# Layer norm of two tiles from a sum of squares and a covariance, with bias and value products moved

**Profile.** How to read it: one execution, slowest core, us unless ns; L and a number is a source line. 1 busy time by engine, 2 the same in 40 slices (tenths; PEclk the granted TensorE clock), 3 DMA queues, 4 the chain that set the end, 5 groups by cost and what they waited for, 6 DMA issues and landing times.

```text
span 176.6 us, 2899 instructions; the slowest of 8 cores (174.5 to 176.6 us)
## 1 busy us (share of the span) xinstructions
PE 161.1 (91%) x1017; PEld 139.9 (79%) x1017; DVE 129.0 (73%) x261; ACT 88.1 (50%) x156; POOL 61.9 (35%) x66
## 2 busy tenths in 40 slices
PE   7739999999999999999999999999999999998810
PEld 7637876998999888888888999998798878777710
DVE  0568598885877546287897657297998798999693
ACT  3604467547655563255584425123767974733410
POOL 2019059761344847073472335122213611000001
PEclk9985899999999999999999999999999999999995
DMA  5896778413176300999978631200000241000001
GB/s 153 150 294 174 293 203 289 132 60 119 23 242 189 146 0 0 289 236 344 330 244 254 256 133 32 89 4 2 0 0 0 90 153 59 0 0 4 0 0 61
DMA packets 9519, 22.29 MB, mean 126 GB/s; under 512 B 1568, under 2 KB 1952, under 8 KB 9504
## 3 DMA queue, kind: packets, MB, share of 16 engines
q1 hardware_dynamic: 9360, 22.04, 41.0%
q10 hardware_dynamic: 144, 0.07, 0.1%
HBM read 21.84 MB, written 0.26 MB: 125 GB/s over the span
## 4 chain that ended last, share of the span: by engine, by line
PE 69%; issue 16%; DMA 5%; DVE 5%; ACT 2%; SPq 1%; POOLq 0%; POOL 0%; DVEq 0%
PE ring L1176 13%; PE ring L1173 13%; PE ring L1172 13%; PE acc L1164 5%; PE acc L1165 5%; PE acc L1166 5%; DMA raw_gu<-mask_dram 5%; PE acc L1211 3%; PE acc L1183 2%; PE acc L1228 2%; PE ring L1189 1%; PE acc L1218 1%; DVE stats L758 1%; ACT y L584 1%; PE acc L1176 1%
## 5 line engine op out<-in xcount | busy, mean ns | idle before, releaser
L430 POOL TENSOR_TENSOR wgu_lo<-raw_gu,wgu_hi 128x512 fp32r<-128x512 f32 x18 | 29.4, 1633 | 35.8 <-ACT wgu_hi L534 35.8
L1173 PE MATMUL ring<-xT_hi,wgu_lo 128*128 128x256 f32 (+1 forms) x120 | 35.6, 318 | 0.0
L1172 PE MATMUL ring<-xT_hi,wgu_hi 128*128 128x256 f32 (+1 forms) x120 | 35.6, 318 | 0.0
L424 POOL TENSOR_TENSOR rstd<-var_eps,minus_half 128x1 f32<-128x1 f32 x19 | 11.0, 579 | 55.0 <-DVE var_eps L765 28.6
L534 ACT CAST wgu_hi<-raw_gu 128x1024 fp32r<-128x1024 f32 x21 | 21.9, 1048 | 5.2 <-DMA raw_gu<-ffn_gu_dram 5.2
L1172 PEld LDWEIGHTS ring<-xT_hi,wgu_hi 128*128 128x128 f32 x120 | 22.8, 190 | 2.1 <-ACT xT_hi L528 0.2
L1173 PEld LDWEIGHTS ring<-xT_hi,wgu_lo 128*128 128x128 f32 x120 | 22.8, 190 | 1.9
L1176 PE MATMUL ring<-xT_lo,wgu_hi 128*128 128x256 f32 (+1 forms) x120 | 23.5, 318 | 0.0
L848 DVE TENSOR_TENSOR wd_lo<-raw_d,wd_hi 128x512 fp32r<-128x512 f32 x16 | 22.6, 1416 | 0.3 <-ACT wd_hi L539 0.3
L562 ACT CAST g_hi<-prod 128x256 fp32r<-128x256 f32 (+2 forms) x17 | 8.0, 470 | 29.2 <-DVE prod L911 29.2
L828 DVE TENSOR_TENSOR wgu_lo<-raw_gu,wgu_hi 128x512 fp32r<-128x512 f32 x18 | 15.6, 869 | 9.2 <-ACT wgu_hi L534 9.2
(11 more groups left out here) (207 smaller groups left out, 341.5 us busy)
## 6 DMA issues: line engine op xcount, KB each, us to landing
raw_gu<-ffn_gu_dram SPq DMA_DIRECT2D x22, 512.0 KB, 5.1
raw_d<-ffn_d_dram SPq DMA_DIRECT2D x22, 256.0 KB, 5.3
x<-x_in_dram SPq DMA_DIRECT2D x4, 256.0 KB, 6.0
raw_gu<-mask_dram SPq DMA_DIRECT2D x4, 256.0 KB, 8.2
raw_gu<-w_mix_dram SPq DMA_DIRECT2D x4, 256.0 KB, 8.4
raw_gu<-w_qkv_dram SPq DMA_DIRECT2D x1, 768.0 KB, 4.3
bo<-b_o_dram SPq DMA_DIRECT2D x1, 256.0 KB, 3.0
raw_gu<-w_o_dram SPq DMA_DIRECT2D x1, 256.0 KB, 4.6
```

Source lines behind the costliest of these rows:

```text
L424: G.tensor_tensor(rstd[:, e:e + 1], var_eps[:, e:e + 1], minus_half[:], ALU.pow).then_inc(rstd_ready, 1)
L430: G.tensor_tensor(lo[:, 0].rearrange("p k m -> p (k m)"), raw_gu[:, r, 0:KC * P], f32(hi[:, 0].rearrange("p k m -> p (k m)")), ALU.subtrac ...
L1172: nc.tensor.matmul(dst, w[0], m[0], start=start and q == 0, stop=False)
L1173: nc.tensor.matmul(dst, w[late], m[1 - late], start=False, stop=False)
```

**Old kernel.**

| | us |
|---|---|
| time, median of 3 runs (lowest, highest) | 179.68 (177.84, 193.73) |
| profiled execution: its own time | 178.44 |
| its span (slowest core, 2) | 176.6 |
| spans of the eight cores | 174.5 to 176.6 |
| PE busy, 1017 matmuls | 161.1 (91%) |
| DVE busy, 261 instructions | 129.0 (73%) |
| ACT busy, 156 instructions | 88.1 (50%) |
| PE busy in 122.60 to 125.80 | 2.87 of 3.20 |
| PE busy in 125.80 to 130.00 | 4.20 of 4.20 |
| PE busy in 130.00 to 134.20 | 4.20 of 4.20 |
| PE busy in 134.20 to 137.75 | 3.37 of 3.55 |
| DVE busy in 125.80 to 130.00 | 4.03 of 4.20 |
| granted TensorE clock in these four stretches | 1.00 |

**Task.**

```python
x = x + layernorm(masked_linear(layernorm(x)))
x = x + layernorm(ffn0(layernorm(x)))             # silu(gate) * up, 1376 wide
x = x + layernorm(attention(layernorm(x)))        # one head of 128; qkv, softmax, out
x = x + layernorm(ffn1(layernorm(x)))             # ternary weights, int8 steps
# layernorm(x) = (x - mean) / sqrt(var + 1e-5), no gain
```

**Change tried.**

- Tile 2 of the third norm (in2): its mean comes from the means of the result and of the input x, its variance from a sum of squares about that mean, which ScalarE makes in place of the normalised y. VectorE makes y.
- Tile 3: its variance is worked out from the variances of result and input and their covariance, one tensor_tensor_reduce on VectorE of acc and the y of the norm before. VectorE makes y, as before.
- xT_low of tile 1 goes behind both y; xT_low of tiles 2 and 3 ahead of own_shift.
- bv_prod is made ahead of the transposition of tile 1; the add into bo and the halves of bo come after the scores.
- qkv(2) (values of tile 2) comes after the scores, and the transpositions of prob stand between the high and the low part of qkv(3); tile 3 is transposed ahead of the low part of qkv(1); q and k of tile 2 in the midst of the second key product. keep_warm(WARM_PROB) is left out.
- The diagonal's three products come after the high part of the output product. The table of Exp is loaded earlier on ScalarE, and q and k are transposed to banks 0 and 1 of acc.

```diff
@@ -70,7 +70,9 @@
          + [("att", 0), ("in3", 0), ("ffn1", 0)])
 NORM = {norm: e for e, norm in enumerate(NORMS)}
-SCALED = [*(("in0", t) for t in range(TT)), *(("in1", t) for t in range(TT)), ("in2", 0), ("in2", 1), ("in2", 2)]
+COUNTED = {norm: n + 1 for n, norm in enumerate(norm for norm in NORMS if norm not in (("in2", 2), ("in2", 3)))}
+
+SCALED = [*(("in0", t) for t in range(TT)), *(("in1", t) for t in range(TT)), ("in2", 0), ("in2", 1)]
 T_IN0, T_IN1, T_IN2, T_IN3 = 0, TT, 2 * TT, 3 * TT
@@ -281,7 +289,7 @@
         def qk_T(h):
-            return acc[:, 2 * h]
+            return acc[:, h]
         def kT(h):
             first = P if h == 0 else 0
@@ -641,11 +649,16 @@
             gate(NU - 2)
             gate(NU - 1)
             norm_in("in2", 0, T_IN2)
+            S.activation(act_scratch[:], minus_half[:], ACT.Exp)
             xT_high(T_IN2, 0, acc[:, 0])
             norm_in("in2", 1, T_IN2)
             xT_high(T_IN2, 1, acc[:, 1])
-            S.activation(act_scratch[:], minus_half[:], ACT.Exp)
-
+            e = NORM["in2", 2]
+            act.wait_ge(x_updated, TT + 3)
+            act.wait_ge(mean_in2_ready, 1)
+            act.wait_ge(transposed, T_IN1 + 3)
+            S.activation(y[:, 2], x[:, 2], ACT.Square, bias=mv[:, e, 0:1], scale=-1.0,
+                         accum_out=square_in2[:]).then_inc(square_in2_ready, 1)
             def qk_copy(t):
@@ -664,15 +677,12 @@
                 S.copy(v_hi[:, toks(*HALVES[h])].rearrange("p (t m) -> p t m", t=2), values(h)).then_inc(v_hi_ready, 1)
             qk_copy(0)
-            norm_in("in2", 2, T_IN2)
             xT_high(T_IN2, 2, acc[:, 2])
             qk_copy(1)
             xT_high(T_IN2, 3, acc[:, 3])
             k_high(0)
             S.activation(qT_hi[:], qk_T(0)[:, 0:P], ACT.Identity, bias=bqk[:, 0:1]).then_inc(q_hi_ready, 1)
             v_high(0)
-            act.wait_ge(bo_ready, 1)
-            S.copy(bo_hi, bo[:]).then_inc(bo_hi_ready, 1)
             k_high(1)
             gu_high(NI + 6)
             act.wait_ge(max_scaled, 1)
@@ -680,6 +690,8 @@
                 c = toks(*HALVES[h])
                 S.activation(prob[:, c], score_bank(h)[:, 0:2 * P], ACT.Exp, bias=neg_max[:], scale=ATT_SCALE,
                              accum_out=row_sum[:, h:h + 1]).then_inc(exp_done, 1)
+            act.wait_ge(bo_ready, 1)
+            S.copy(bo_hi, bo[:]).then_inc(bo_hi_ready, 1)
             v_high(1)
             for h in range(2):
                 act.wait_ge(prob_transposed, h + 1)
@@ -965,6 +977,51 @@
                 for g in SPLITS_AT.get(u, ()):
                     up_down_low(g)
+            e = NORM["in1", 3]
+            V.tensor_scalar(cov_scale[:], var_eps[:, e:e + 1], rstd[:, e:e + 1], 2.0 / D,
+                            ALU.mult, ALU.mult).then_inc(cov_scale_ready, 1)
+
+            def mean_in2(t):
+
+                e_m, e_x, e = NORM["ffn0", t], NORM["in1", t], NORM["in2", t]
+                dve.wait_ge(rstd_ready, roots(e_m))
+                V.tensor_scalar(mv[:, e, 0:1], mv[:, e_m, 0:1], rstd[:, e_m:e_m + 1], mv[:, e_x, 0:1],
+                                ALU.mult, ALU.add).then_inc(mean_in2_ready, 1)
+
+            def residual_mean(t):
+
+                residual("ffn0", t, acc[:, t])
+                mean_in2(t)
+
+            def covariance():
+
+                dve.wait_ge(cov_scale_ready, 1)
+                V.tensor_tensor_reduce(out=prod[:, 1], in0=acc[:, 3], in1=y[:, 3], scale=cov_scale[:], scalar=0.0,
+                                       op0=ALU.mult, op1=ALU.add, accum_out=cov_in2[:]).then_inc(cov_in2_ready, 1)
+
+            def var_of_squares():
+
+                e = NORM["in2", 2]
+                dve.wait_ge(square_in2_ready, 1)
+                V.tensor_scalar(var_eps[:, e:e + 1], square_in2[:], 1.0 / D, EPS, ALU.mult, ALU.add).then_inc(var_ready, 1)
+
+            def var_of_sum():
+
+                e_m, e_x, e = NORM["ffn0", 3], NORM["in1", 3], NORM["in2", 3]
+                dve.wait_ge(cov_in2_ready, 1)
+                dve.wait_ge(rstd_ready, roots(e_m))
+                V.tensor_scalar(slope_in2[:], mv[:, e_m, 1:2], rstd[:, e_m:e_m + 1], cov_in2[:],
+                                ALU.mult, ALU.add).then_inc(slope_in2_ready, 1)
+                dve.wait_ge(slope_in2_ready, 1)
+                V.tensor_scalar(var_eps[:, e:e + 1], slope_in2[:], rstd[:, e_m:e_m + 1], var_eps[:, e_x:e_x + 1],
+                                ALU.mult, ALU.add).then_inc(var_ready, 1)
+
+            def norm_in2(t):
+
+                dve.wait_ge(x_updated, TT + t + 1)
+                dve.wait_ge(mean_in2_ready, t - 1)
+                norm_in("in2", t, T_IN2)
+
             dve.wait_ge(x_shifted, 1)
             result_norms("ffn0", A_FFN0, HALVES[0])
             residual("ffn0", 0, acc[:, 0])
@@ -980,17 +1037,16 @@
             result_norm("ffn0", A_FFN0, 2)
             in_shift("in2", 1)
             xT_low(T_IN2, 0, acc[:, 0])
-            result_norm("ffn0", A_FFN0, 3, meanwhile=lambda: residual("ffn0", 2, acc[:, 2]))
-            dve.wait_ge(x_updated, TT + 3)
-            norm("in2", 2, x[:, 2])
-            residual("ffn0", 3, acc[:, 3])
-            in_shift("in2", 2)
-            dve.wait_ge(x_updated, TT + 4)
-            norm("in2", 3, x[:, 3])
+            result_norm("ffn0", A_FFN0, 3, meanwhile=lambda: residual_mean(2))
+            covariance()
+            var_of_squares()
+            var_of_sum()
+            residual_mean(3)
+            norm_in2(2)
+            norm_in2(3)
             xT_low(T_IN2, 1, acc[:, 1])
-            norm_in("in2", 3, T_IN2)
-            dve.wait_ge(bv_prod, 1)
-            V.tensor_tensor(bo[:], bo[:], ring[:, 3], ALU.add).then_inc(bo_ready, 1)
+            xT_low(T_IN2, 2, acc[:, 2])
+            xT_low(T_IN2, 3, acc[:, 3])
             def k_low(h):
@@ -1010,10 +1066,8 @@
                 dve.wait_ge(scored, h + 1)
                 V.reduce_max(row_max[:, h:h + 1], score_bank(h)[:, 0:2 * P], AX).then_inc(maxed, 1)
-            xT_low(T_IN2, 2, acc[:, 2])
             own_shift("ffn0")
             V.tensor_scalar(neg_mean[:], mv[:, NORM["in2", 0], 0:1], -1.0, None, ALU.mult).then_inc(neg_mean_ready, 1)
-            xT_low(T_IN2, 3, acc[:, 3])
             dve.wait_ge(q_hi_ready, 1)
             k_low(0)
             V.scalar_tensor_tensor(out=qT_lo[:], in0=qk_T(0)[:, 0:P], scalar=bqk[:, 0:1], in1=f32(qT_hi[:]),
@@ -1028,8 +1082,8 @@
             dve.wait_ge(maxed, 2)
             V.tensor_scalar(neg_max[:], row_max[:, 1:2], row_max[:, 0:1], -ATT_SCALE, ALU.max, ALU.mult
                             ).then_inc(max_scaled, 1)
-            dve.wait_ge(bo_hi_ready, 1)
-            V.tensor_tensor(bo_lo, bo[:], f32(bo_hi), ALU.subtract).then_inc(bo_lo_ready, 1)
+            dve.wait_ge(bv_prod, 1)
+            V.tensor_tensor(bo[:], bo[:], ring[:, 3], ALU.add).then_inc(bo_ready, 1)
             dve.wait_ge(exp_done, 2)
             V.tensor_scalar(row_total[:], row_sum[:, 0:1], row_sum[:, 1:2], None, ALU.add).then_inc(summed, 1)
             v_low(1)
@@ -1043,6 +1097,8 @@
                                    op0=ALU.mult, op1=ALU.subtract).then_inc(diag_lo_ready, 1)
             V.tensor_scalar(eps_total[:], row_total[:], row_total[:], EPS,
                             ALU.mult, ALU.mult).then_inc(eps_scaled, 1)
+            dve.wait_ge(bo_hi_ready, 1)
+            V.tensor_tensor(bo_lo, bo[:], f32(bo_hi), ALU.subtract).then_inc(bo_lo_ready, 1)
             dve.wait_ge(oT_hi_ready, 1)
             V.tensor_tensor(oT_lo[:], acc[:, 3, 0:P], f32(oT_hi[:]), ALU.subtract).then_inc(oT_lo_ready, 1)
             up_low(NI + 7)
@@ -1312,8 +1368,11 @@
             transpose_tile(T_IN2, 0, acc[:, 0])
             for u in (b1, b2):
                 down_tile(u, 3)
+            pe.wait_ge(attw_lo_ready, KC)
+            pe.wait_ge(prod_ready, NU)
+            pe.wait_ge(bv_lo_ready, 1)
+            matmuls(ring[:, 3], [((oT_hi[:], oT_lo[:]), (wo(wide_hi), wo(wide_lo)))]).then_inc(bv_prod, 1)
             transpose_tile(T_IN2, 1, acc[:, 1])
-
             def qkv(t, a, before_low=lambda: None):
@@ -1335,10 +1394,14 @@
             def key_1():
+                def wait_low():
+                    transpose_qk((2,)).then_inc(qk_transposed, 1)
+                    pe.wait_ge(xT_lo_ready, T_IN2 + TT)
+
                 pe.wait_ge(xT_hi_ready, T_IN2 + TT)
-                pe.wait_ge(xT_lo_ready, T_IN2 + 3)
+                pe.wait_ge(xT_lo_ready, T_IN2 + 2)
                 matmuls_late(kT(1), [((wk(wide_hi, k), wk(wide_lo, k)), xT(k, toks(*HALVES[1]))) for k in range(KC)],
-                             1, lambda: pe.wait_ge(xT_lo_ready, T_IN2 + TT)).then_inc(k1_prod, 1)
+                             1, wait_low).then_inc(k1_prod, 1)
             def score(h):
                 c = toks(*HALVES[h])
@@ -1346,33 +1409,29 @@
                 matmuls_late(score_bank(h)[:, 0:2 * P], [((qT_hi[:], qT_lo[:]), (kT_hi[:, c], kT_lo[:, c]))],
```

(52 more changed lines are left out.)

**Estimate beforehand.** TensorE was taken to bound the kernel up to the attention output. Terms summing to 2.3 to 2.7 us slower, taken at a little less over a level of 178.8 us, gave 180.8 us, 8 times in 10 between 178.0 and 183.0.

**Outcome.** Slower: a run takes 2.0% more time than it did.

| | before | changed |
|---|---|---|
| time, median of 4 executions (us) | 179.53 | 184.64 |
| lowest, highest (us) | 177.84, 193.73 | 181.72, 186.63 |
| ratio, changed to before (95% interval) | | 1.0198 (1.0133 to 1.0263) |

The kernel became slower, outside the predicted range.

A forecast was written before the change was run, and what follows sets the result against it.

The forecast's parts named there:

- TensorE bounds the stretch: From the first feed-forward product's end to the attention output, TensorE is busy for all 8.4 us, 125.8 to 134.2.
- Both normalised tiles come within half a microsecond of where they were: Third norm: y of tile 2 at about 129.9 instead of 129.5 us, of tile 3 at 130.4 instead of 130.8.
- The high half of tile 3 comes late: Behind tile 1's late low half (130.4 us, before 129.54); second key product at about 132.5, as before, after a second wait.
- the sum: All the terms up to the attention output together: 2.3 to 2.7 us slower, including the bias product moved forward (0.7 us).
- Key and query are handed over behind eight key products: Ahead of the scores: kT_hi at about 133.7 instead of 132.07 us, scores at 135.2 instead of 134.26; 1.0 us lost.
- The value products queue up behind the scores: Tile 2's twelve (some 1.4 us) and tile 3's delay the product with the values to about 140.3 from 138.01, 2.3 late.
- The bias products behind the output's high ones: At the attention output: the bias products, now behind the output's high products, add up to 0.4 us.
- every wait counts: In the stretch up to the attention output, every wait the new order puts in front of busy TensorE costs time.
- The opposite case: Value products fill the softmax's wait, tile 3 comes earlier, warming is gone: the kernel ends 1 us sooner, at 177.8 us.

**Why the prediction was wrong.**

I forecast 180.8 us, 2.0 over the kernel before, within 178.0 to 183.0; the changed kernel took 184.64. It became slower for two reasons. An undisturbed core takes 3.3 us longer from the last feed-forward statistics to those of the attention output (19.4 instead of 16.1 us), because TensorE's products, and with them the bias sum and the low halves, were put in another order: the new order with the old statistics costs 3.5 us. And the idle time that this order leaves on TensorE lets its clock fall to half on some cores: for some 13 us on the profiled core 7, which needed 184.9 us where undisturbed cores needed 177.7 to 180.7. With small matmuls put into the idle time, and nothing else changed, the kernel took 181.95 us in the median, and all four executions lay within 0.2 us, against 178.79 for the kernel before. Of the changed kernel's own four executions, the two with no core under a mean clock of 0.96 took 181.72 and 183.03 us and the two with such cores 186.26 and 186.63.

The points of the prediction:

- TensorE bounds the stretch, and each wait put in front of it counts. Right: behind the stretch nothing moved (35.3 us to the end on undisturbed cores, as before).
- Both normalised tiles come within half a microsecond of where they were, and TensorE waits 0.6 us for tile 2. The places were right (0.15 us later and 0.42 us earlier); the wait was only 0.2 us. With the new statistics alone the stretch grew by 0.8 us and the kernel took 178.98 us, no measurable difference; 0.36 us of this was a wait that the transpositions of tile 3, moved ahead, no longer filled. Within the new order the new statistics save 0.2 us. What VectorE was freed of brought little: its covariance takes 0.74 us, against 0.68 us for the statistics it replaces, and the residual of tile 3 comes ahead of both normalisations.
- The high half of tile 3 comes late, and the second key product starts where it did, after a wait. It waited 0.84 us and started 0.27 us late, which the sum lacks.
- Key and query are handed over behind eight key products, so the scores come 1.0 us late. Right in kind: they came 1.3 us late. With the handover put back ahead of the key products the stretch was 1.0 us shorter.
- The value products queue up behind the scores, and the product with the values comes 2.3 us late in all. It came 2.95 us late. With the value products of tile 2 alone moved behind the scores, in the kernel before, it came 1.26 us late although the scores came 0.5 us early, and the stretch grew by 1.23 us.
- The bias products behind the output's high ones add up to 0.4 us. They added 0.36 us alone and 0.33 us in the changed kernel.
- The sum, 2.3 to 2.7 us, was mis-sized by 0.6 us or more: 0.4 in the way up to the scores and 0.3 from there to the product with the values. I then took less than it for the forecast, with no row that called for that; the runs call for more.
- The step that failed is what is missing behind "every wait counts": I counted the waits as time and not as idle time of TensorE with a consequence. The profile before shows a granted clock of 1.00 throughout this stretch with TensorE busy for 4.98 of 5 us; in the changed kernel it is busy for 3.40 of 5.50 us there, and on core 7 the fall comes 2.4 us later. Of the 32 core executions of the changed kernel 4 had a mean clock under 0.96, of 32 with the new order alone 10 (186.49 us, ratio 1.043), of 32 with the waits filled none, of 80 with the new statistics alone none, of 104 of the kernel before none (an earlier execution of it, of 193.73 us, has no clocks on record). In executions, some core was under 0.96 in 2 of 4, 4 of 4 and, with the waits filled, 0 of 4. With eight cores and the slowest as the metric, one such core in a run is enough. This, with the 1.3 us by which the forecast was short on undisturbed cores (2.0 against 3.3), is why the upper end of the range, 183.0 us, was too low: the two executions without such a core took 181.72 and 183.03.
- The opposite case, in which the value products fill the wait for the softmax, was tested by moving them alone: the kernel became 0.4% slower.

The Trainium skill, in "TensorE: Matmul & The Clock Gate", section "What's actually happening", states that TensorE's clock has two levels, that the lower is the default and that activity releases the upper. The rows agree as to the levels: 0.50 and 1.00, and 0.21 and 0.11 us from matmul to matmul of 128 columns. By that rule the warming of 8 matmuls that the change drops and the waits that it adds belong to the same account. On the profiled cores 0 and 7, though, the fall began 12.6 and 12.8 us into the stretch, ahead of where the dropped warming would stand (14.9 in the kernel with the waits filled), so its absence can't have led to these falls. Open: which cores fall is not settled by these runs; the waits are the same within 0.03 us on all of them, yet in the profiled run two cores ran at half clock from a little over 2 us behind the start of the scores, core 4 for some 3 us late in the stretch, and the others not at all. How much each of the three fills does wasn't tried. With the handover of query and key put back, which removes the wait of 1.13 us ahead of the scores, no profiled core fell early, but five of eight still fell for some 3 us late in the stretch. Nor was the bias product moved forward tried alone.

**What to carry to other kernels.**

Count the products that stand in TensorE's queue between a result and its next user: a product that filled a wait ahead of the scores for nothing is paid for behind them (1.2 us here for the twelve of one tile), and can leave a hole where it was. Then look at the granted clock as a second price of each hole, on every core, since one core in eight sets the time. Before work is moved off VectorE, see that it was what TensorE waited for.

**What the runs showed of the hardware.**

- Ahead of the fall of the granted clock on core 7 of the changed kernel stood waits of 2.1 us in 5.5, none longer than 1.13 us, and then 2.6 us in which TensorE was busy for 2.54 and at whose end the clock fell. The clock stayed at half for some 13 us, although TensorE was busy for 3.57 of the first 4 us of these, 3.25 of the next and all of the third.
- A kernel whose waits are the same on all cores can have this on some cores and not on others, and so spread by 5 us between executions (181.72 to 186.63); with the waits filled the spread was 0.2 us.
- The table for Exp took 1.28 us on ScalarE and fell wholly into a wait there: the high half of tile 0 behind it started 1.39 us ahead of the statistics of tile 3, before and after. The Trainium skill, in "ScalarE: Activation LUTs", section "What ACT_TABLE_LOAD costs", states 1283 ns for the load, which agrees, and 1380 ns of DRAIN besides, about 2.66 us for a switch. No such second part shows on core 2 of the changed kernel: the operation ahead ends at 120.18, the load runs from 120.20 to 121.48 and the next ACTIVATE starts at 121.49, so the switch took 1.3 us in this place, and the measurement decides.
